# One program block, residual sums on TensorE, and a new order in time mixing for a decoder layer on eight cores

## The chip, the cores and the metric

The kernel runs on one Trainium2 chip, on all 8 of its cores (two dies of four). Each core computes one of 8 sequences of 128 positions by 256 channels. The cores share no data, so the metric, device microseconds of the slowest core, is the time of the core that happens to take longest. On a core there are five engines, each with its own program: TensorE (PE, with PEld its weight loads), VectorE (DVE), ScalarE (ACT), GpSimd (POOL) and SyncE (SP), which here only issues transfers. Engines wait for each other on semaphores.

## The reference

A layer in three parts, each followed by a residual sum and a layer norm without learned factors:

```python
x = layernorm(x + gated_delta_attention(x))      # 16 key heads, 32 value heads, w_out 4096 x 256
x = layernorm(x + wkv(time_decay, time_first, k=x, v=ctx))
x = layernorm(x + top4_of_32_experts(x) + shared_small_chunks(x))

def wkv_step(aa, bb, pp, k, v):                  # per channel, over 128 positions
    ww = u + k;  q = max(pp, ww)
    e1 = exp(pp - q);  e2 = exp(ww - q)
    y = (e1 * aa + e2 * v) / (e1 * bb + e2)
    ww2 = pp + w;  q2 = max(ww2, k)
    e1b = exp(ww2 - q2);  e2b = exp(k - q2)
    return (e1b * aa + e2b * v, e1b * bb + e2b, q2), y
```

## The kernel before, in words

**Attention** is one program block (`attention`, from L226). What each engine does is a list of named pieces (`PE_ORDER`, `DVE_ORDER` and so on, L84 to L108), followed piece by piece. The last pieces are the eight output projections `o0` to `o7` (L542): each adds four products of 128x128 by 128x256, in full fp32, into one PSUM bank, `outbank`. `o0` stands some 35 us before the end of the block, `o7` is its last work. After `o7` VectorE adds the residual to the bank (L875), and then all engines meet at the block's end (L229) and start the second block.

**Mixing and experts** is the second block (`mix_and_experts`, from L1052). A layer norm (L1005) is five steps on VectorE, with one power on GpSimd in their midst (L1018): statistics, their aggregate, epsilon, the power, and the scaling of `acc`. TensorE transposes the result (L1161) and ScalarE copies it out as `key`. TensorE then multiplies without use, to keep its clock up (`keep_clock`, 12 products at L1163, 4 at L1168, one at L1173).

Time mixing runs along the free axis with `tensor_tensor_scan`: a running maximum `pp` (L1278), four differences, four clampings, four exponentials on ScalarE (L1234 to L1238), the scans `bb` (L1296) and `aa` (L1301), then numerator and denominator, the reciprocal (L1305) and the product (L1308). GpSimd makes `eb2v`, `ev` and the numerator `num` (L1386 to L1394). TensorE transposes the product back (L1166), VectorE adds the residual (L1312) and norms again; TensorE and ScalarE transpose and copy (L1171, L1242), and the router's logits follow (L1177).

**Experts.** There are 12 tiles, each a `gate` product, an `up` product, `h = silu(gate) * up * weight` on VectorE (L1365), a transposition (`turn`) and a `down` product that adds into `dbank`. The weights of `gate` and `up` are each split in a high part, which ScalarE copies out (`split_hi`, L1121), and a low part, which VectorE gets by subtraction (`split_lo`, L1130; 128x768 for the first eight tiles). A product is then three terms for each half of the channels (`TERMS`, L1022). VectorE's first four subtractions stand between steps of mixing, as `EARLY_LO` says; the others come two to a tile. Routing (L1333 to L1355) is a chain of small steps on VectorE, which the first `h` needs.

**Weights** pass through a ring of 20 slabs (`Ring`, L167): 8 in attention, and 12 more (`more_slabs`) in SBUF that attention leaves. SP issues the loads in order, each once the slab's last content is used or split.

## Time and profile before

| | |
|---|---|
| median of 3 runs | 232.38 us (231.98 to 232.67) |
| profiled execution | 231.03 us; span of its slowest core (core 4) 229.2 us |
| spans of cores 0 to 3 | 226.5, 225.4, 226.6, 227.4 us |
| spans of cores 4 to 7 | 229.2, 229.1, 229.1, 228.3 us |
| busy on core 4 | PE 194.4 us (85%), DVE 149.5 (65%), ACT 136.1 (59%), POOL 89.6 (39%) |

Core 4 has three stretches: attention to 156.2 us, mixing to about 174 us, experts to 224.7 us, and then the last norm and the store.
### The profile page before, as it was taken

To read this page: it belongs to the slowest core of one execution; us is meant where nothing else is said; L and a number is where in the kernel's file an instruction comes from. 1 tells how busy PE (TensorE), PEld (TensorE's weight loads), DVE (VectorE), ACT (ScalarE), POOL (GpSimd) and SP (SyncE) were. 2 spreads that over 40 slices of the span, in tenths; PEclk is the share of its full clock that TensorE was granted. 3 is DMA by queue.
4 is the path that set the end of the run, shared out by engine and by line. 5 is a ranking of instruction groups with operands and counts; after the bars stand their busy time and mean duration, and the time that the engine had idled before them with its cause. 6 is when DMAs were issued, how large, how long until landed. Compare 5 with 4: busy or idle time off the path is not lost. (4 is left out here: it accounts for less than half of the span.)

```text
span 229.2 us, 5074 instructions; the slowest of 8 cores (225.4 to 229.2 us)
## 1 busy us (share of the span) xinstructions
PE 194.4 (85%) x1886; PEld 166.4 (73%) x1886; DVE 149.5 (65%) x378; ACT 136.1 (59%) x334; POOL 89.6 (39%) x105
## 2 busy tenths in 40 slices
PE   3399499672996989999898989994949999999992
PEld 2399498562963567979786888883748899988881
DVE  0089989866999994597485004304987986887412
ACT  2049951379017876868989688464704666677320
POOL 4010175789980639919936943431330000000000
PEclk9999958999598899999999999998879999999997
DMA  4986699835067222262001200447999989920000
GB/s 106 306 269 239 207 286 299 352 103 176 0 212 241 102 94 97 94 179 96 4 6 44 96 0 3 121 132 196 295 311 327 292 216 308 312 110 3 0 0 23
DMA packets 11736, 35.85 MB, mean 156 GB/s; under 512 B 1984, under 2 KB 2752, under 8 KB 11456
## 3 DMA queue, kind: packets, MB, share of 16 engines
q1 hardware_dynamic: 11712, 35.53, 50.1%
q8 instruction: 15, 0.25, 0.5%
q14 instruction: 9, 0.07, 0.1%
HBM read 35.38 MB, written 0.15 MB: 155 GB/s over the span
## 5 line engine op out<-in xcount | busy, mean ns | idle before, releaser
L436 PE MATMUL bank<-xT,slabs 128*128 128x128 f32 x256 | 37.6, 315 | 3.8 <-DVE c L768 2.2
L436 PEld LDWEIGHTS bank<-xT,slabs 128*128 128x128 f32 x256 | 36.4, 229 | 5.0 <-issue 4.6
L1018 POOL TENSOR_TENSOR rstd<-rstd,powers 128x1 f32<-128x1 f32 x3 | 1.6, 546 | 58.1 <-DVE rstd L1011 58.1
L1191 PE MATMUL gbank<-wr,xr 128*128 128x384 f32 (+1 forms) x72 | 17.8, 381 | 0.5 <-DVE wr L1135 0.3
L445 PE MATMUL bank<-slabs,xT 128*128 128x512 f32 x32 | 17.9, 688 | 0.0
L906 POOL TENSOR_TENSOR Lc<-decay,c 128x512 f32<-128x512 f32 x8 | 11.1, 1381 | 16.7 <-issue 7.2
L859 DVE TENSOR_TENSOR xg<-bank,sz 128x512 f32<-128x512 f32 x8 | 5.5, 684 | 18.1 <-PE bank L532 18.1
L752 DVE SCALAR_TENSOR_TENSOR kq<-bank,pack,kq 128x127 f32<-128x127 f32 (+2 forms) x60 | 16.0, 341 | 0.7 <-ACT kq L601 0.7
L1365 DVE SCALAR_TENSOR_TENSOR h<-sg,cw,ubank 128x96 f32<-128x96 f32 (+1 forms) x48 | 12.4, 322 | 5.4 <-PE ubank L1191 5.2
L1191 PE MATMUL ubank<-wr,xr 128*128 128x384 f32 (+1 forms) x72 | 15.8, 353 | 0.0
L898 POOL TENSOR_TENSOR vv<-vv,tap_prod 128x508 f32<-128x508 f32 (+2 forms) x12 | 15.2, 1271 | 0.9
L455 PE MATMUL bank<-ones,sq 128*128 128x1 f32 x64 | 9.2, 265 | 7.3 <-ACT sq L614 7.3
L455 PEld LDWEIGHTS bank<-ones,sq 128*128 128x128 f32 x64 | 9.3, 219 | 8.2 <-ACT sq L614 7.6
L894 POOL TENSOR_TENSOR tap_prod<-rawv,pack 128x508 f32<-128x508 f32 (+2 forms) x12 | 12.6, 1054 | 6.7 <-ACT vv L601 5.9
L550 PE MATMUL outbank<-slabs,Y 128*128 128x256 f32 x64 | 15.0, 385 | 0.0
L1191 PEld LDWEIGHTS gbank<-wr,xr 128*128 128x128 f32 x72 | 13.0, 188 | 2.0 <-DVE wr L1135 0.6
L1135 DVE TENSOR_TENSOR wr<-more_slabs,wr 128x768 fp32r<-128x768 f32 (+1 forms) x12 | 12.1, 1045 | 3.3 <-ACT wr L1128 3.3
L1191 PEld LDWEIGHTS ubank<-wr,xr 128*128 128x128 f32 x72 | 13.0, 188 | 1.0
L1257 ACT ACTIVATE hT<-hbank 128x384 f32<-128x384 f32 (+1 forms) x12 | 6.3, 526 | 12.3 <-PE hbank L1199 12.3
L1210 PE MATMUL dbank<-more_slabs,hT 128*128 128x256 f32 x56 | 13.2, 379 | 0.0
L1135 DVE TENSOR_TENSOR wr<-slabs,wr 128x768 fp32r<-128x768 f32 (+1 forms) x12 | 12.3, 1043 | 1.3 <-ACT wr L1128 1.3
L550 PEld LDWEIGHTS outbank<-slabs,Y 128*128 128x128 f32 x64 | 11.7, 190 | 1.9 <-issue 0.4
(192 smaller groups left out, 466.7 us busy)
## 6 DMA issues: line engine op xcount, KB each, us to landing
slabs<-in_weights SPq DMA_DIRECT2D x36, 512.0 KB, 6.4
slabs<-in_weights SPq DMA_DIRECT2D x12, 384.0 KB, 4.1
more_slabs<-in_weights SPq DMA_DIRECT2D x12, 384.0 KB, 9.5
more_slabs<-in_weights SPq DMA_DIRECT2D x8, 512.0 KB, 9.6
decay<-decay_rows SPq DMA_DIRECT2D x2, 1024.0 KB, 11.2
pack<-in_pack SPq DMA_DIRECT2D x1, 224.5 KB, 7.6
xT<-in_xT SPq DMA_DIRECT2D x1, 128.0 KB, 2.4
val<-in_ctxT SPq DMA_DIRECT2D x1, 128.0 KB, 9.7
```

The costliest lines, as they stand in the source:

```text
L436: last = mm(out[:, a * S:a * S + S], w[:, k, a * P:a * P + P], xT[:, k, :], start=(k == 0), stop=(k == KT - 1))
L445: last = mm(out[:], xT[:, k, :], w[:, k, :], start=(k == 0), stop=(k == KT - 1))
L455: last = mm(out[:, x * HG + b:x * HG + b + 1], sq[:, g % 2, b, x, :], ones[:], start=True, stop=True)
L550: last = mm(outbank[:, 0:D], Y[:, g % 2, p, :], w[:, p, :], start=(g == 0 and p == 0), stop=(g == NG - 1 and p == PG - 1))
L752: v.scalar_tensor_tensor(at, rows[:, a, 0:S - d], convw[:, x, g, a, TAPS - 1 - d:TAPS - d], at, ALU.mult, ALU.add).then_inc(step, 1)
L894: gp.tensor_tensor(tap_prod[:, :, d:], source(x, g)[:, :, 0:S - d], w.to_broadcast([P, TILES, S - d]), ALU.mult).then_inc(step, 1)
L898: gp.tensor_tensor(at, at, tap_prod[:, :, d:], ALU.add).then_inc(step, 1)
L906: gp.tensor_tensor(three(Lc[:, g % 2]), three(decay[:, g]), c[:, g * PG:(g + 1) * PG].unsqueeze(2).to_broadcast([P, PG, S]), ALU.mult).the ...
L1135: nc.vector.tensor_tensor(wr[1][:, at, 0:n], ring.take(dve, kind, c), wr[0][:, at, 0:n], ALU.subtract).then_inc(ring.split[kind], 1)
L1191: last = mm(bank[c % 2][:, 0:n], xr[x][:, k, :], w[y][:, k, :], start=(k == 0 and x == y), stop=(k == KT - 1 and x == 1))
L1210: last = mm(dbank[:, 0:D], hT[:, c % 2, i * P:i * P + P], w[:, i, :], start=(c == 0 and i == 0), stop=(c == NT - 1 and i == n - 1))
L1365: last = v.scalar_tensor_tensor(h[:, c % 2, at], sg[:, c % 2, at], cw[:, c * EXPERTS + e:c * EXPERTS + e + 1], ubank[c % 2][:, at], ALU.mu ...
```

## The change

- **One block.** `build` opens one program block and `outbank`, and both functions put their code in it. The meeting at the first block's end goes; SP, ACT, POOL (and DVE, as it did) wait for the last of attention's output projections instead. The semaphores of both parts live side by side. The bank `tbank` goes, and `hbank[0]` takes its place.
- **Residual sums on TensorE.** Identity times `acc` is added in the bank itself: ahead of `o0`'s products, ahead of the mixing's transposition, and ahead of the first `down`. The mixing's result is put there by a product with the identity (accumulating) in place of a transposition. The three additions on VectorE go, and each norm reads its bank.
- **Mixing's chain.** `eb2v` moves from GpSimd to VectorE; `aa` comes ahead of `den`; the exponential of `eb2` comes first and each has its own signal; reciprocal and product are cut in two halves of 128 columns, and TensorE takes each half by itself; GpSimd's `num` waits until `den` is summed.
- **Weight subtractions.** Those of the second and third weight slab (`SPLITS[1]`, `SPLITS[2]`) are cut in halves. The second slab's stand behind the clampings and behind the product with the reciprocal; the third's, which stood whole behind that product, stand between the second norm's aggregate and epsilon and behind that norm. The first and the fourth stay whole and where they were.
- **First expert product.** Its terms are sorted so that those of the high part come first, and TensorE waits for the low part only ahead of the last two.

```diff
             pe.wait_ge(y_ev, g + 1)
             if g == 0:
...
+                pe.wait_ge(acc_loaded, 16)
+                mm(outbank[:, 0:D], ident, acc[:], start=True, stop=False)
...
             dve.wait_ge(ring.used["o"], NG)
-            dve.wait_ge(acc_loaded, 16)
-            v.tensor_tensor(acc[:], acc[:], outbank[:, 0:D], ALU.add).then_inc(out_added, 1)
-            dve.wait_ge(out_added, 1)
...
+def layer_norm(v, dve, acc, total, stats, mv, rstd, ln, done, meanwhile=lambda: None):
+
+    v.bn_stats(stats[:], total).then_inc(ln, 1)
     dve.wait_ge(ln, done + 1)
     v.bn_aggr(mv[:], stats[:]).then_inc(ln, 1)
+    meanwhile()
     dve.wait_ge(ln, done + 2)
     v.tensor_scalar(rstd[:], mv[:, 1:2], LN_EPS, None, ALU.add).then_inc(ln, 1)
     dve.wait_ge(ln, done + 4)
-    v.tensor_scalar(acc[:], acc[:], mv[:, 0:1], rstd[:], ALU.subtract, ALU.mult).then_inc(ln, 1)
+    v.tensor_scalar(acc[:], total, mv[:, 0:1], rstd[:], ALU.subtract, ALU.mult).then_inc(ln, 1)
...
+            mm(dbank[:, 0:D], ident, acc[:], start=True, stop=False)
             keep_clock(WARM_MIX)
-            pe.wait_ge(y_step, 1)
             for k in range(KT):
-                last = tr(dbank[:, k * P:k * P + P], num[:, k, :], ident)
+                pe.wait_ge(y_step, k + 1)
+                last = mm(dbank[:, k * P:k * P + P], num[:, k, :], ident, start=False, stop=(k == KT - 1))
...
-            keep_clock(1)
+            mm(dbank[:, 0:D], ident, acc[:], start=True, stop=False)
...
-            pe.wait_ge(x_lo, 1)
+            pe.wait_ge(x_hi, 1)
...
+                first = SPLITS[0] == (kind, c)
+                terms = sorted(((k, x, y) for k in range(KT) for x, y in TERMS), key=lambda z: (first and z[1], z[0]))
+                for m, (k, x, y) in enumerate(terms):
+                    if first and x and not terms[m - 1][1]:
+                        pe.wait_ge(x_lo, 1)
...
-            dve.wait_ge(summed, 1)
-            layer_norm(v, dve, acc, stats, mv, rstd, ln, LN1)
+            layer_norm(v, dve, acc, dbank[:, 0:D], stats, mv, rstd, ln, LN1, lambda: split_lo(dve, *SPLITS[2], (0,)))
...
-            pool.wait_ge(exps, 1)
-            gp.tensor_tensor(eb2v[:, :, 1:], eb2[:, :, 1:], val[:], ALU.mult).then_inc(eb2v_done, 1)
-            pool.wait_ge(exps, 2)
+            pool.wait_ge(exps, 3)
             gp.tensor_tensor(ev[:], e2[:], val[:], ALU.mult).then_inc(ev_done, 1)
-            pool.wait_ge(exps, 3)
-            pool.wait_ge(scan_done, SCANS - 1)
+            pool.wait_ge(exps, 4)
+            pool.wait_ge(scan_done, SCANS)
```

VectorE in time mixing, from the last clamping to the second norm's scaling. The lines are each kernel's own; `wr` is the low part of a weight slab, `e` is `e1` or `e2`. Before:

```order
L1292 TENSOR_SCALAR e<-ediff 128x256
L1135 TENSOR_TENSOR wr<-slabs,wr 128x768
L1296 SCALAR_TENSOR_TENSOR bb<-eb 128x258
L1299 TENSOR_TENSOR den<-e,bb 128x256
L1301 SCALAR_TENSOR_TENSOR aa<-eb,eb2v 128x258
L1303 TENSOR_TENSOR den<-den,e 128x256
L1305 RECIPROCAL den<-den 128x256
L1308 TENSOR_TENSOR num<-num,den 128x256
L1135 TENSOR_TENSOR wr<-slabs,wr 128x768
L1312 TENSOR_TENSOR acc<-acc,dbank 128x256
L1007 BN_STATS stats<-acc 128x6
L1009 BN_AGGR mv<-stats 128x2
```

Changed:

```order
L1292 TENSOR_SCALAR e<-ediff 128x256
L1130 TENSOR_TENSOR wr<-slabs,wr 128x384
L1296 TENSOR_TENSOR eb2v<-eb,val 128x2x128
L1298 SCALAR_TENSOR_TENSOR bb<-eb 128x258
L1300 SCALAR_TENSOR_TENSOR aa<-eb,eb2v 128x258
L1303 TENSOR_TENSOR den<-e,bb 128x256
L1305 TENSOR_TENSOR den<-den,e 128x256
L1308 RECIPROCAL den<-den 128x128 x2
L1312 TENSOR_TENSOR num<-num,den 128x128 x2
L1130 TENSOR_TENSOR wr<-slabs,wr 128x384
L1003 BN_STATS stats<-dbank 128x6
L1005 BN_AGGR mv<-stats 128x2
```

`eb2v` now stands on VectorE, `aa` ahead of both steps of `den`, reciprocal and product are halved, the addition is gone, and three halves of 384 columns stand in place of two whole subtractions in and behind the chain; the scaling of `acc` follows the last row.

TensorE from the join to the first expert product, before:

```order
L1149 UNCONDITIONAL_BRANCH
L1161 MATMUL tbank<-const,acc 128x128 x2
L1157 MATMUL gbank<-step_w,const 128x256 x12
L1166 MATMUL dbank<-const,num 128x128 x2
L1157 MATMUL gbank<-step_w,const 128x256 x4
L1171 MATMUL tbank<-const,acc 128x128 x2
L1157 MATMUL gbank<-step_w,const 128x256
L1177 MATMUL hbank<-gate,x2T 128x32 x2
L1191 MATMUL gbank<-wr,xr 128x384 x6
```

Changed:

```order
L1147 UNCONDITIONAL_BRANCH
L1159 MATMUL hbank<-const,acc 128x128 x2
L1161 MATMUL dbank<-acc,const 128x256
L1155 MATMUL gbank<-step_w,const 128x256 x12
L1165 MATMUL dbank<-const,num 128x128 x2
L1155 MATMUL gbank<-step_w,const 128x256 x4
L1170 MATMUL hbank<-const,acc 128x128 x2
L1172 MATMUL dbank<-acc,const 128x256
L1176 MATMUL hbank<-gate,x2T 128x32 x2
L1193 MATMUL gbank<-wr,xr 128x384 x6
```

One of the two branches at the join is left, and two products of `acc` with the identity are new: one ahead of the twelve idle products, one in place of the single idle product.

## Rows read from the trace of the kernel before

**Rows 1.** Windows of core 4: busy us, then clock, DMA share, GB/s.
```profile
169.00:170.00 1.00, 0.90 (x3) 0.82 (x4) 1.00 (x3) 0.00 (x0) 0.00 (x0) 0.50 1.06 332
...
202.00:210.00 8.00, 8.00 (x41) 6.68 (x40) 6.56 (x11) 5.09 (x8) 0.00 (x0) 1.00 0.07 26
```

**Rows 2.** Timeline, core 4, join: start us, us, engine, line, operation, [idle<-releaser].
```profile
152.61 3.62 PE L550 MATMUL outbank<-slabs,Y 128*128 128x256 f32 x16
...
156.27 0.42 DVE L875 TENSOR_TENSOR acc<-acc,outbank 128x256 f32<-128x256 f32 x1 [7.99 <-PE outbank L550]
...
157.24 0.43 DVE L1007 BATCH_NORM_STATS2 stats<-acc 128x6 f32<-128x256 f32 x1 [0.55 <-PEq L229]
...
159.20 0.69 PE L1161 MATMUL tbank<-const,acc 128*128 128x128 f32 x2 [2.97 <-DVE acc L1013]
...
160.44 0.70 DVE L1278 TENSOR_TENSOR_SCAN pp<-step_w,key 128x258 f32<-128x258 f32 x1 [0.43 <-ACT key L1230]
```

**Rows 3.** Query of line 229, the first block's end: DVE's own event.
```profile
L229 DVEq EVENT_SEMAPHORE  x1: 21/21/21, 157.1 to 157.1; - x1
```

**Rows 4.** Timeline, core 4, inside time mixing, DVE and POOL.
```profile
163.03 0.95 DVE L1135 TENSOR_TENSOR wr<-slabs,wr 128x768 fp32r<-128x768 f32 x1
...
163.65 1.42 POOL L1386 TENSOR_TENSOR eb2v<-eb,val 128x256 f32<-128x256 f32 x1 [4.95 <-ACT eb L1235]
...
163.90 0.69 DVE L1296 TENSOR_TENSOR_SCAN bb<-eb 128x258 f32<-128x258 f32 x1
...
164.70 0.65 DVE L1299 TENSOR_TENSOR den<-e,bb 128x256 f32<-128x256 f32 x1
...
165.03 0.91 POOL L1388 TENSOR_TENSOR ev<-e,val 128x256 f32<-128x256 f32 x1
...
165.27 1.22 DVE L1301 TENSOR_TENSOR_SCAN aa<-eb,eb2v 128x258 f32<-128x258 f32 x1
...
166.41 0.39 DVE L1303 TENSOR_TENSOR den<-den,e 128x256 f32<-128x256 f32 x1
...
166.64 0.71 POOL L1391 TENSOR_TENSOR num<-e,aa 128x256 f32<-128x256 f32 x1 [0.70 <-DVE aa L1301]
...
166.84 1.75 DVE L1305 RECIPROCAL den<-den 128x256 f32<-128x256 f32 x1
...
168.63 0.42 DVE L1308 TENSOR_TENSOR num<-num,den 128x256 f32<-128x256 f32 x1
```

**Rows 5.** Timeline, core 4, mixing's result to the experts.
```profile
169.10 0.69 PE L1166 MATMUL dbank<-const,num 128*128 128x128 f32 x2 [2.90 <-DVE num L1308]
...
170.28 0.43 DVE L1007 BATCH_NORM_STATS2 stats<-acc 128x6 f32<-128x256 f32 x1
...
171.78 0.41 DVE L1013 TENSOR_SCALAR acc<-acc,mv,rstd 128x256 f32<-128x256 f32 x1 [0.67 <-POOL rstd L1018]
...
174.19 0.19 DVE L1333 COPY hit<-hbank 128x32 f32<-128x32 f32 x1
...
179.51 1.31 PE L1191 MATMUL gbank<-wr,xr 128*128 128x384 f32 x6 [0.32 <-DVE wr L1135]
```

**Rows 6.** Timeline of core 5, whose clock was full there.
```profile
169.31 0.44 PE L1166 MATMUL dbank<-const,num 128*128 128x128 f32 x2 [1.36 <-DVE num L1308]
...
172.00 0.41 DVE L1013 TENSOR_SCALAR acc<-acc,mv,rstd 128x256 f32<-128x256 f32 x1 [0.67 <-POOL rstd L1018]
...
174.05 0.19 DVE L1333 COPY hit<-hbank 128x32 f32<-128x32 f32 x1
```

**Rows 7.** Timeline, core 4, TensorE behind the first output projection.
```profile
124.67 0.66 PE L539 MATMUL bank<-const,xg 128*128 128x128 f32 x4 [0.82 <-POOL xg L352]
```

**Rows 8.** Timeline, core 4, the end.
```profile
224.74 0.42 DVE L1371 TENSOR_TENSOR acc<-acc,dbank 128x256 f32<-128x256 f32 x1 [4.93 <-PE dbank L1210]
```

**Rows 9.** The page's transfers: KB each, median us from issue to landing.
```profile
slabs<-in_weights SPq DMA_DIRECT2D x36, 512.0 KB, 6.4
...
xT<-in_xT SPq DMA_DIRECT2D x1, 128.0 KB, 2.4
```

More of the change, by code:

```diff
@@ L223, with attention @@
 GATE_STEPS = 17
-def attention(nc, acc, const, powers, ring, mix, t):
+def attention(nc, block, whole, outbank, acc, const, powers, ring, mix, t):
     ctx = ExitStack()
@@ L1049, with mix_and_experts @@
 ROUTE_END = ROUTE_LARGE + 2
-def mix_and_experts(nc, acc, const, powers, ring, mix, t):
+def mix_and_experts(nc, block, whole, outbank, acc, const, powers, ring, mix, t):
     ctx = ExitStack()
@@ L1059, in sem @@
         def sem(name):
-            return ctx.enter_context(nc.semaphore(name))
+            return whole.enter_context(nc.semaphore(name))
         R = S + 1
@@ L1128, in split_hi, with split_lo @@
             nc.scalar.activation(wr[0][:, at, 0:slab_width(kind, c)], slab, ACT.Copy).then_inc(w_hi, 1)
-        def split_lo(dve, kind, c):
+        def split_lo(dve, kind, c, halves=(0, 1)):
             at, m = split_place(kind, c)
@@ L1134, in split_lo @@
             dve.wait_ge(w_hi, m + 1)
-            nc.vector.tensor_tensor(wr[1][:, at, 0:n], ring.take(dve, kind, c), wr[0][:, at, 0:n], ALU.subtract
-                                    ).then_inc(ring.split[kind], 1)
+            cols = slice(n * halves[0] // 2, n * (halves[-1] + 1) // 2)
+            last = nc.vector.tensor_tensor(wr[1][:, at, cols], ring.take(dve, kind, c)[:, cols], wr[0][:, at, cols],
+                                           ALU.subtract)
+            if halves[-1] == 1:
+                last.then_inc(ring.split[kind], 1)
         LN1, LN2, LN3 = LN_STEPS, 2 * LN_STEPS, 3 * LN_STEPS
@@ L1188, in inner @@
                 wait_count(pe, read, c - 1)
-                for k in range(KT):
-                    for x, y in TERMS:
-                        last = mm(bank[c % 2][:, 0:n], xr[x][:, k, :], w[y][:, k, :], start=(k == 0 and x == y),
-                                  stop=(k == KT - 1 and x == 1))
+                first = SPLITS[0] == (kind, c)
[3 more added lines that the diff above has]
+                        pe.wait_ge(x_lo, 1)
+                    last = mm(bank[c % 2][:, 0:n], xr[x][:, k, :], w[y][:, k, :], start=(m == 0), stop=(m == len(terms) - 1))
                 last.then_inc(ring.used[kind], 1)
@@ L1292, in _ @@
             v.tensor_scalar(e1[:], ediff[:], -1.0, 0.0, ALU.mult, ALU.min).then_inc(args_done, 1)
[L1293 to L1294 removed]
+            split_lo(dve, *SPLITS[1], (0,))
+            dve.wait_ge(mix.loaded, 16 * mix.nload)
             dve.wait_ge(exps, 1)
+            v.tensor_tensor(eb2v[:, :, 1:], eb2[:, :, 1:], val[:], ALU.mult).then_inc(eb2v_done, 1)
+            dve.wait_ge(exps, 2)
             v.tensor_tensor_scan(flat(bb), flat(eb1), flat(eb2), 0.0, ALU.mult, ALU.add).then_inc(scan_done, 1)
[L1297 removed]
+            dve.wait_ge(eb2v_done, 1)
+            v.tensor_tensor_scan(flat(aa), flat(eb1), flat(eb2v), 0.0, ALU.mult, ALU.add).then_inc(scan_done, 1)
+            dve.wait_ge(exps, 4)
             dve.wait_ge(scan_done, 6)
             v.tensor_tensor(den[:], e1[:], bb[:, :, 0:S], ALU.mult).then_inc(scan_done, 1)
[L1300 to L1302 removed]
+            dve.wait_ge(scan_done, 8)
             v.tensor_tensor(den[:], den[:], e2[:], ALU.add).then_inc(scan_done, 1)
             dve.wait_ge(scan_done, SCANS)
[L1305 to L1310 removed]
+            for k in range(KT):
+                v.reciprocal(den[:, k], den[:, k]).then_inc(scan_done, 1)
+            for k in range(KT):
+                dve.wait_ge(scan_done, SCANS + 1 + k)
+                dve.wait_ge(num_step, 2)
+                v.tensor_tensor(num[:, k], num[:, k], den[:, k], ALU.mult).then_inc(y_step, 1)
+            split_lo(dve, *SPLITS[1], (1,))
             dve.wait_ge(y_tr, 1)
[L1312 to L1314 removed]
+            layer_norm(v, dve, acc, dbank[:, 0:D], stats, mv, rstd, ln, LN1, lambda: split_lo(dve, *SPLITS[2], (0,)))
             count = [0]
@@ L1325, in _ @@
             spread = lambda x: x.to_broadcast([P, NE])
-            for kind, i in SPLITS[EARLY_LO[2]:EARLY_LO[3]]:
-                split_lo(dve, kind, i)
+            split_lo(dve, *SPLITS[2], (1,))
+            split_lo(dve, *SPLITS[3])
             dve.wait_ge(x_ev, 1)
@@ L1370, in _ @@
             dve.wait_ge(ring.used["down"], NT)
-            v.tensor_tensor(acc[:], acc[:], dbank[:, 0:D], ALU.add).then_inc(summed, 1)
-            dve.wait_ge(summed, 2)
-            layer_norm(v, dve, acc, stats, mv, rstd, ln, LN2)
+            layer_norm(v, dve, acc, dbank[:, 0:D], stats, mv, rstd, ln, LN2)
         @block.gpsimd
@@ L1406, in build @@
         mix = Mix(ctx, nc)
-        attention(nc, acc, const, powers, ring, mix, t)
-        mix_and_experts(nc, acc, const, powers, ring, mix, t)
+        outbank = ctx.enter_context(nc.psum_tensor("outbank", [P, 512], F32))
+        block = ctx.enter_context(nc.Block())
+        attention(nc, block, ctx, outbank, acc, const, powers, ring, mix, t)
+        mix_and_experts(nc, block, ctx, outbank, acc, const, powers, ring, mix, t)
 def masks():
```

52 lines of the change are left out of this document (16 added, 36 removed).

## The prediction, made before the changed kernel ran

> **What bounds the kernel now.** I read the windows first, to see which stretch runs at the pace of which engine; then the timeline of each stretch that the change touches, following the one event that each engine waits for; then the same timeline on another core, to tell the clock from the work. In the experts TensorE is busy through whole windows at the full clock, while the transfers are nearly over [rows 1]: the stage is TensorE's, so what starts it earlier ends it earlier. Between attention's last product and the experts the order is the other way round. One thread runs from engine to engine, and most of it is VectorE: join [rows 2], scans, reciprocal and product [rows 4], second norm and routing [rows 5]. TensorE's products in there keep its clock up and nothing waits for them unless they overrun. Even the experts' first tiles hang on VectorE: the third gate product starts at 179.51, released by a weight subtraction [rows 5], behind a chain of routing, first `h` and subtraction that begins with the copy of the logits at 174.19. So I sum what the change does to the time of that copy, and add the end.
>
> **The join.** Attention's last products end at 156.23 (152.61 + 3.62), the addition starts 0.04 later, the statistics start at 157.24 [rows 2]. Without addition and meeting they could start at 156.27, a gain of 0.97. One branch is still there, and now behind the wait. Its cost has no row of its own; between the meeting's event at 157.1 and the statistics lies at most 0.14 [rows 2, 3], so I take 0.13 and a gain of **0.84**. The bounds are 0.97 and 0.42, the addition alone, if the 0.55 of idle time stays. SP, ACT and POOL start earlier by the same, and nothing waits for them there.
>
> **The first transposition.** On core 4 it took 0.69 for two at the low clock; on core 5 the same pair at the full clock took 0.44 [rows 2, 6]. TensorE's idle time ahead of it falls from 2.97 to about 2.1, so the clock, 0.50 in such a place [rows 1], may not have fallen. Gain 0 to 0.25, taken **0.12**. The added product with `acc` stands behind it, 0.45 at the full clock (3.62 for eight [rows 2]), and pushes only idle products.
>
> **Mixing's chain.** Counted from `pp` at 160.44 [rows 2], the subtraction starts at 2.59, `bb` at 3.46, the reciprocal at 6.40, the product at 8.19 [rows 4]. Two steps there are longer than their kind: `den` 0.65 against 0.39 for the next sum, `aa` 1.22 against 0.69 for `bb`, each over the time in which GpSimd multiplies (163.65 to 165.07, 165.03 to 165.94). The change takes GpSimd's `eb2v` away but leaves `ev`. The subtraction's row is 0.95, but the next step starts after 0.87 (163.03 to 163.90): rows overlap by some 0.08. So I estimate 0.34 from issue to issue for a step of 0.42, 0.65 for a scan (0.69, and some time for a wait), and 0.44 for half a subtraction. Changed: half 2.59 to 3.03, `eb2v` to 3.37, `bb` to 4.02, `aa` to 4.67, `den` to 5.01, its sum with the gap of a wait to 5.43, the reciprocals with their gap 1.79 to 7.22. The exponentials are no limit, since `eb2`'s argument now comes first. Somewhere in the run, most likely in the gap ahead of `den`'s second step, `ev` comes in and holds VectorE once; I price it as `aa` was held, 1.22 - 0.69 = 0.53. So the product starts at 7.75 instead of 8.19: **0.44**. Bounds: 0.97 if `ev` never holds VectorE, and 0.06 if it holds it for its whole 0.91. GpSimd's `num` and the sum behind it take 0.71 each [rows 4] and are hidden under 1.79 of reciprocals.
>
> The Trainium skill says in "SBUF — State Buffer", section "Who interferes with whom", that a VectorE instruction with two SBUF inputs and a GpSimd instruction that reads SBUF exclude each other, for the whole instruction, and that one with a single SBUF input does not. The trace agrees: both stretched steps have two SBUF inputs, and the reciprocal, with one, keeps 1.75 beside GpSimd's `num`. By that rule VectorE waits for the whole of `ev`; at the 0.71 of an undisturbed row the gain here would be 0.26 and not 0.44, by the row of `aa` it is 0.44.
>
> **From the product to the statistics.** Before, 1.65 (168.63 to 170.28 [rows 4, 5]): the product, its transposition, then the addition, which also waited for a whole subtraction. Changed: halves at 0 and 0.20, the second done at 0.45, its product on TensorE about 0.40 with the signals on both sides (half of 0.44 or 0.69 and its latency [rows 5, 6]), statistics at 0.90 to 1.05; VectorE's half subtraction ends at 0.84, ahead of that. Gain 0.60 to 0.75, taken **0.70**.
>
> **The second norm.** Half a subtraction now stands ahead of epsilon, and GpSimd's power and the scaling wait behind it: a loss of **0.44**, all of it in line. From the scaling to the logits' copy core 4 took 2.41 (171.78 to 174.19 [rows 5]) and core 5 2.05 (172.00 to 174.05 [rows 6]). The difference is the clock: at 0.50 [rows 1] the four idle products overran the scaling. A shorter chain leaves TensorE idle for less than the 2.90 of now, so I take **0.15** of the 0.36 as gained. Behind the scaling VectorE now has 0.33 (0.41 - 0.08) + 0.44 + 0.87 + 0.34 = 1.98 of work ahead of the copy, just inside 2.05: no loss.
>
> **The first expert product** starts some 0.15 earlier by its sorted terms. I count nothing: the third gate product waits for VectorE anyway [rows 5].
>
> **The end.** The last addition goes, 0.42 [rows 8]: **0.42**.
>
> **Attention.** The product ahead of `o0` costs 0.45. Behind `o0` TensorE waited 0.82 for GpSimd [rows 7], which hides it: 0. Without that cover, 0.45 lost.
>
> **Norms out of PSUM.** Six reads come out of a bank instead of SBUF. An addition with one input from a bank took 0.42, one without 0.39 [rows 2, 4]: up to 0.18 lost, taken **0.10**.
>
> **The sum.** -0.84 - 0.12 - 0.44 - 0.70 + 0.44 - 0.15 - 0.42 + 0.10 = -2.13. The profiled execution, 231.03 with a span of 229.2 and 1.8 around it, becomes 228.9. It was 1.35 under the median of the runs; I carry the difference over: 232.38 - 2.13 = 230.25, said as 230.2. All best ends together give -3.3 (229.1), all worst ones -0.5 (231.9).
>
> **The rivals.**
> *GpSimd gets no turn in the run of VectorE's steps*, and `ev` ends early or late without holding it. For it speaks that `bb` ran undisturbed at 0.69 while GpSimd's `eb2v` was waiting [rows 4]; against it, that there is a gap ahead of `den`'s sum. Then 0.53 more is gained: 229.7.
> *The experts wait for weights.* TensorE is there 1.7 earlier, the transfers start 0.84 earlier; if they were the limit, 0.9 is lost: 231.1. Against it: in the window from 202 on the transfers are at 0.07 while TensorE is full [rows 1], so the last weights lie there long before use.
> *The change does not do what it says at its two ends*: the idle time at the join stays and the product ahead of `o0` is uncovered on the slowest core. Then 0.42 is gained at the join, and 0.45 lost: 231.1. For it speaks that every engine still takes a branch there.
> *Slower: the code behind the branch is not there.* The place is the join on VectorE, whose wait for the last product now stands ahead of the branch. If the code has to be fetched then, over queues that are full, the price lies between a transfer on empty queues, 2.4, and the median slab on full ones, 6.4 [rows 9]; at 4.4, put on top of the sum, the time is 234.7. It decides from 2.1 on. Against it: behind the meeting, after the same kind of branch, the statistics started within 0.14 [rows 2, 3].
>
> The Trainium skill says in "Runtime: NRT & Kernel Launch", section "Instruction fetch mechanics", that a taken branch to a page that isn't held forces a fetch before the engine goes on. The start within 0.14 of the event shows no such fetch in this trace; by the rule the time would be the fourth rival's, by the row it is the forecast.
>
> **How the numbers follow.** Forecast 0.62, the first rival 0.15, weights 0.06, ends 0.12, fetch 0.05. The likeliest is 230.2. The range 228.8 to 231.5 holds the centres of the first four with some 0.3 to 0.4 for terms that miss and the runs' own spread; fetch and the far ends, less than 0.2 together, are left out. Under 0.3% (0.7 us) a measurement of this kernel can't be told from no change. Faster by more: nearly all of the forecast and first rival, most of the second and third, 0.87; within: the weak ends of these, 0.08; slower 0.05.
>
> **What the changed profile would show.** Statistics about 0.17 after attention's last product (right), or over 0.5 (join wrong). From `pp` to the first half product 7.2 (no hold), 7.75 (forecast) or over 8. One step of VectorE there longer than its kind by about 0.5, and only one. From there to the second norm's statistics about 1.0. A norm of 1.9 instead of 1.5 from statistics to scaling. From scaling to the logits' copy 2.05, or 2.4 where the clock was at its lower level. From that copy to the third gate product still 5.3. If that last stretch shrinks, or attention's last product is late by 0.5, or TensorE idles among the experts for weights, the prediction is wrong in its frame and not only in a size.

## The result, and the profile after

Over 22 runs of each the changed kernel took 231.7 us in the median, the kernel before 233.8. The ratio is 0.990, with a 95% interval of 0.987 to 0.993. Put on the 232.38 of the runs shown ahead of the prediction, that is 230.0. Some executions, of any kernel, are disturbed (cores of one die at a lower clock, the time some per cent longer); medians contain them and ratios leave them out, so the two can differ, and where too few others are left there is no ratio. The changed kernel ran again in a later session of 12 runs: 231.2, ratio 0.996 (0.990 to 1.001). So the size of the gain, by time alone, is known to about half a per cent.

The stages are known far better, as below. In the following table E is the end of attention's last product on each core, and each stage is the mean over the eight cores of the profiled execution. A stage ends where the next begins.

| stage | before | after | after, second profile |
|---|---|---|---|
| E itself, from the span's start | 154.99 | 156.36 | 154.12 |
| E to first statistics | 1.01 | 0.22 | 0.22 |
| statistics to scaling | 1.50 | 1.50 | 1.50 |
| scaling to `pp` | 1.61 | 1.65 | 1.72 |
| `pp` to first product `num` x `den` | 8.19 | 7.73 | 7.73 |
| product to second statistics | 1.66 | 1.21 | 1.11 |
| statistics to scaling | 1.50 | 1.84 | 1.84 |
| scaling to logits' copy | 2.19 | 2.60 | 2.35 |
| copy to third gate product | 5.33 | 5.32 | 5.32 |
| third gate product to last product | 45.20 | 45.15 | 45.18 |
| last product to the output's issue | 2.42 | 2.10 | 2.10 |
| all behind E | 70.61 | 69.32 | 69.08 |

So the part of the program that the change touches became 1.3 and 1.5 shorter, not 2.13. E is another matter. It lies between 151.5 and 160.7 from core to core in the two profiles of after, and between 152.9 and 156.5 in the one of before. Averaged over the eight cores, and over the runs that the later session's ratio rests on, the span was 228.2 us before (12 runs) and 226.6 changed (9 runs): 1.6 less, with a 95% interval of 0.9 to 2.2. That is what the stages give, so E takes part in the scatter and has no clear part in the gain.

The timeline of the changed kernel's core 4 follows, at the place of [rows 2] (start us, us, engine, line, operation, [idle<-releaser]):

```profile
149.68 3.62 PE L549 MATMUL outbank<-slabs,Y 128*128 128x256 f32 x16
...
153.53 0.43 DVE L1003 BATCH_NORM_STATS2 stats<-outbank 128x6 f32<-128x256 f32 x1 [8.19 <-PE outbank L549]
...
155.03 0.54 DVE L1010 TENSOR_SCALAR acc<-outbank,mv,rstd 128x256 f32<-128x256 f32 x1 [0.67 <-POOL rstd L1015]
...
155.62 0.44 PE L1159 MATMUL hbank<-const,acc 128*128 128x128 f32 x2 [2.33 <-DVE acc L1010]
...
156.62 0.70 DVE L1278 TENSOR_TENSOR_SCAN pp<-step_w,key 128x258 f32<-128x258 f32 x1 [0.18 <-ACT key L1229]
```

The products end at 153.30, and the statistics start at 153.53. TensorE still idles 2.33 ahead of the transposition, but here at the full clock (0.44 for the pair). The scaling that reads the bank has grown from 0.41 to 0.54. The same core inside time mixing, at the place of [rows 4]:

```profile
159.21 0.55 DVE L1130 TENSOR_TENSOR wr<-slabs,wr 128x384 fp32r<-128x384 f32 x1
159.68 0.42 DVE L1296 TENSOR_TENSOR eb2v<-eb,val 128x256 f32<-128x256 f32 x1
160.02 0.69 DVE L1298 TENSOR_TENSOR_SCAN bb<-eb 128x258 f32<-128x258 f32 x1
160.62 1.16 DVE L1300 TENSOR_TENSOR_SCAN aa<-eb,eb2v 128x258 f32<-128x258 f32 x1
161.70 0.39 DVE L1303 TENSOR_TENSOR den<-e,bb 128x256 f32<-128x256 f32 x1
162.13 0.42 DVE L1305 TENSOR_TENSOR den<-den,e 128x256 f32<-128x256 f32 x1
162.59 1.76 DVE L1308 RECIPROCAL den<-den 128x128 f32<-128x128 f32 x2
164.35 0.49 DVE L1312 TENSOR_TENSOR num<-num,den 128x128 f32<-128x128 f32 x2
...
159.92 1.31 POOL L1386 TENSOR_TENSOR ev<-e,val 128x256 f32<-128x256 f32 x1 [4.93 <-ACT e L1237]
```

One step is longer than its kind, and only one: `aa`, 1.16. GpSimd's `ev` starts at 159.92, within the run of VectorE's steps, and ends at 161.23: both are stretched. Now core 5, from mixing's result to the logits, at the place of [rows 6], and two of its windows (busy us of PE, PEld, DVE, ACT and POOL, then clock, DMA share, GB/s):

```profile
172.11 0.71 PE L1165 MATMUL dbank<-const,num 128*128 128x128 f32 x4 [3.02 <-DVE num L1312]
172.66 3.43 PE L1155 MATMUL gbank<-step_w,const 128*128 128x256 f32 x8
...
174.70 0.54 DVE L1010 TENSOR_SCALAR acc<-dbank,mv,rstd 128x256 f32<-128x256 f32 x1 [0.67 <-POOL rstd L1015]
...
175.88 0.57 PE L1170 MATMUL hbank<-const,acc 128*128 128x128 f32 x2
...
177.60 0.19 DVE L1334 COPY hit<-hbank 128x32 f32<-128x32 f32 x1
```

```profile
172.00:174.00 2.00, 1.89 (x8) 1.67 (x9) 1.83 (x7) 0.00 (x0) 0.00 (x0) 0.71 1.03 292
174.00:176.00 2.00, 2.00 (x6) 1.44 (x6) 1.33 (x4) 0.00 (x0) 0.55 (x1) 0.50 0.91 287
```

Here is what ate part of the gain. The scaled result is in SBUF at 175.24, but TensorE starts its transposition at 175.88, since the four idle products before it run at half the clock: the granted clock is 0.50, which is 1.2 GHz of 2.4, and they last 3.43. From scaling to copy this core takes 2.90. Cores 4 to 7 of this profile take 2.86 to 2.90; in the second profile cores 2 and 7 take 2.90 and 2.82, and all the others 2.18.

The two ends are the last places, core 5, at the places of [rows 7, 8]:

```profile
126.43 0.70 PE L547 MATMUL outbank<-acc,const 128*128 128x256 f32 x2
126.97 1.89 PE L549 MATMUL outbank<-slabs,Y 128*128 128x256 f32 x8
129.15 0.66 PE L536 MATMUL bank<-const,xg 128*128 128x128 f32 x4 [0.29 <-POOL xg L349]
...
228.15 0.43 DVE L1003 BATCH_NORM_STATS2 stats<-dbank 128x6 f32<-128x256 f32 x1 [4.93 <-PE dbank L1209]
...
229.63 0.54 DVE L1010 TENSOR_SCALAR acc<-dbank,mv,rstd 128x256 f32<-128x256 f32 x1 [0.65 <-POOL rstd L1015]
```

TensorE's wait for `xg` was 0.40 to 0.83 on the eight cores before (0.82 in [rows 7]) and is 0.29 here: the added product lay in it. So it is on 12 of the 16 cores of the two profiles (0.27 to 0.39 left). On the other four no such wait is left, so there the product may have cost something; how much was not measured.

### The profile page after: what moved, and what is told of

Its sections match the earlier page's. It is cut to its first block, busy times and chain, and to the rows that moved or that the text cites. A ratio compares the mean times of both kernels' runs of the same rounds, so it can differ in the third digit from the quotient of the medians.

```text
span 232.3 us, 5080 instructions; the slowest of 8 cores (224.9 to 232.3 us)
## 1 busy us (share of the span) xinstructions
PE 197.3 (85%) x1892; PEld 168.4 (72%) x1892; DVE 147.5 (63%) x380; ACT 136.2 (59%) x334; POOL 88.6 (38%) x104
## 4 chain that ended last, share of the span: by engine, by line
PE 30%; issue 29%; DVE 18%; DMA 9%; POOL 6%; ACT 6%; SPq 1%; POOLq 0%; DVEq 0%; ACTq 0%
PE outbank L549 5%; PE bank L442 4%; DMA decay<-decay_rows 4%; DVE kq L751 3%; PE bank L433 3%; DMA pack<-in_pack 3%; PE bank L529 2%; DVE decay L775 2%; DMA decay_rows<-decT 2%; PE bank L461 2%; ACT squares L676 2%; POOL vv L894 2%; DVE prod L819 2%; POOL tap_prod L890 1%; PE bank L510 1%
## 5 line engine op out<-in xcount | busy, mean ns | idle before, releaser
L433 PE MATMUL bank<-xT,slabs 128*128 128x128 f32 x256 | 37.1, 313 | 4.1 <-DVE c L767 3.1
L433 PEld LDWEIGHTS bank<-xT,slabs 128*128 128x128 f32 x256 | 35.7, 226 | 5.7 <-issue 5.6
L442 PE MATMUL bank<-slabs,xT 128*128 128x512 f32 x32 | 17.4, 670 | 0.0
L452 PEld LDWEIGHTS bank<-ones,sq 128*128 128x128 f32 x64 | 11.0, 252 | 8.8 <-ACT sq L613 7.6
L452 PE MATMUL bank<-ones,sq 128*128 128x1 f32 x64 | 10.7, 289 | 7.3 <-ACT sq L613 7.3
L1130 DVE TENSOR_TENSOR wr<-slabs,wr 128x768 fp32r<-128x768 f32 (+2 forms) x14 | 12.4, 912 | 1.3 <-ACT wr L1122 1.3
```

Source lines behind the costliest of these rows:

```text
L433: last = mm(out[:, a * S:a * S + S], w[:, k, a * P:a * P + P], xT[:, k, :], start=(k == 0), stop=(k == KT - 1))
L442: last = mm(out[:], xT[:, k, :], w[:, k, :], start=(k == 0), stop=(k == KT - 1))
L452: last = mm(out[:, x * HG + b:x * HG + b + 1], sq[:, g % 2, b, x, :], ones[:], start=True, stop=True)
L1130: last = nc.vector.tensor_tensor(wr[1][:, at, cols], ring.take(dve, kind, c)[:, cols], wr[0][:, at, cols], ALU.subtract)
```

## The experiments

The first theory was: the terms of the sum are right, and the rest of it was given back at one place, four idle products that overrun at the low clock. Its rivals were that the gain of the first runs is chance, that GpSimd's `ev` does not hold VectorE, and that the half subtraction in the second norm costs more than it brings. "All behind E" is the sum of the stages as in the table.

**The changed kernel again.** No edit.

> The changed kernel once more, beside the kernel before, for the spans of all cores. Theory A (the rows): between attention's last product and the third gate product the changed kernel is 0.9 us shorter on average over the cores, and 0.3 us shorter at the end, so 1.2 us in all, ratio 0.995. Theory B (the runs so far): the ratio is 0.990, 2.4 us, so over 1 us must come from a place that these rows do not cover, attention or its luck. B is told by attention's end on the eight cores of this profile against those of before.

Measured: 231.2 in the median, ratio 0.996 (0.990 to 1.001), all behind E 69.08. Every stage repeats to 0.03 but those that hold TensorE's clock: scaling to `pp`, product to statistics, scaling to copy. So these are what differs from one execution to the next behind E, by 0.24 in the sum. The rest of the spread is E.

**One block, and nothing else.**

The block that each of the two functions opened goes, one is opened around both, and SP, ACT and POOL wait for attention's last product by a line of their own. The addition on VectorE stays.

```diff
-        block = ctx.enter_context(nc.Block())
...
+            sp.wait_ge(ring.used["o"], NG)
...
+            act.wait_ge(ring.used["o"], NG)
...
+            pool.wait_ge(ring.used["o"], NG)
...
+        block = ctx.enter_context(nc.Block())
```

> The kernel before with one program block alone: the meeting at attention's end goes, the addition on VectorE and all else stay. Theory A: the statistics start 0.65 to 0.7 us after attention's last product instead of 1.01 (0.04, the addition 0.42, a branch of 0.18 as in the changed kernel), a gain of 0.35 us, ratio 0.9985, which a measurement can hardly tell from none. Theory B: the one block also moves something inside attention, and the gain is about 1.4 us, ratio 0.994.

Measured: 245.6 in the median of 13 runs (231.7 to 253.1), ratio 0.998 (0.991 to 1.005). The join took 0.70 on every core instead of 1.01. Timeline of core 4:

```profile
153.82 0.42 DVE L872 TENSOR_TENSOR acc<-acc,outbank 128x256 f32<-128x256 f32 x1 [8.00 <-PE outbank L547]
154.48 0.43 DVE L1004 BATCH_NORM_STATS2 stats<-acc 128x6 f32<-128x256 f32 x1 [0.24 <-DVE acc L872]
```

The meeting of the engines was worth 0.31 and the addition on VectorE with its wait another 0.48 (0.70 to 0.22). The 0.24 between the two rows holds the wait for the addition and the branch; the branch alone can't be over 0.24. All behind E was not shorter, 70.65 against 70.61: scaling to copy took 2.60 instead of 2.19, on two cores 3.32 and 3.36. A gain of 0.31 vanished in the clock.

**Mixing's chain alone**, with whole subtractions and everything else as before.

Parts of its edit, TensorE's wait for each half and the moves of `eb2v` and `aa`:

```diff
-            pe.wait_ge(y_step, 1)
             for k in range(KT):
+                pe.wait_ge(y_step, k + 1)
                 last = tr(dbank[:, k * P:k * P + P], num[:, k, :], ident)
...
+            v.tensor_tensor(eb2v[:, :, 1:], eb2[:, :, 1:], val[:], ALU.mult).then_inc(eb2v_done, 1)
...
+            dve.wait_ge(eb2v_done, 1)
+            v.tensor_tensor_scan(flat(aa), flat(eb1), flat(eb2v), 0.0, ALU.mult, ALU.add).then_inc(scan_done, 1)
...
-            gp.tensor_tensor(eb2v[:, :, 1:], eb2[:, :, 1:], val[:], ALU.mult).then_inc(eb2v_done, 1)
```

> The kernel before with mixing's chain alone rearranged (eb2v on VectorE, aa ahead of den, reciprocal and product in halves, the numerator behind den); whole subtractions, the addition and both blocks stay. Theory A: from pp to the first half product the time is 0.44 longer than the changed kernel's 7.73, since a whole subtraction stands ahead, so 8.15 against 8.19 before: nothing gained there; and the result's addition still waits for a whole subtraction. Ratio 1.000. Rival: the rearrangement itself saves 0.5 us, and the half subtraction is worth nothing.

Measured: ratio 1.000 (0.995 to 1.005); `pp` to product 8.14, product to statistics 1.73. Without halved subtractions the new order of the chain gains 0.05, and its rows (core 4) say why:

```profile
164.58 0.42 DVE L1298 TENSOR_TENSOR eb2v<-eb,val 128x256 f32<-128x256 f32 x1
164.92 0.69 DVE L1300 TENSOR_TENSOR_SCAN bb<-eb 128x258 f32<-128x258 f32 x1
165.52 1.16 DVE L1302 TENSOR_TENSOR_SCAN aa<-eb,eb2v 128x258 f32<-128x258 f32 x1
...
164.43 1.70 POOL L1392 TENSOR_TENSOR ev<-e,val 128x256 f32<-128x256 f32 x1 [4.81 <-ACT e L1238]
```

`aa` was 1.16 here too, beside an `ev` that lasted 1.70. So of the chain's 0.46 in the changed kernel 0.41 comes from the half subtraction (8.14 to 7.73).

**Fifteen idle products instead of twelve ahead of mixing's result.**

```diff
-WARM_MIX, WARM_NORM = 12, 4
+WARM_MIX, WARM_NORM = 15, 4
```

> The changed kernel with 15 idle products instead of 12 ahead of the mixing's result. In the changed kernel TensorE idles for 3.0 us there on the cores with a full clock, the clock falls at or just behind the result's products, and the four idle products behind them overrun the scaling by up to 0.7 us (scaling to the logits' copy 2.90 instead of 2.18). Theory A: with 1.3 us more of work the gap is 1.7, the clock stays, the stretch from scaling to the copy is 2.2 on most cores and from the product to the statistics 1.1 on all: 0.5 us better than the changed kernel, ratio to before 0.993 where the changed one has 0.995. Rival: the clock has nothing to do with it, and the stretch stays at 2.9.

Measured: ratio 0.989 (0.984 to 0.993). Core 5:

```profile
160.15 6.64 PE L1155 MATMUL gbank<-step_w,const 128*128 128x256 f32 x30
168.51 0.71 PE L1165 MATMUL dbank<-const,num 128*128 128x128 f32 x4 [1.73 <-DVE num L1312]
169.06 1.89 PE L1155 MATMUL gbank<-step_w,const 128*128 128x256 f32 x8
171.70 0.44 PE L1170 MATMUL hbank<-const,acc 128*128 128x128 f32 x2 [0.75 <-DVE acc L1010]
```

TensorE idles 1.73 instead of 3.02 and keeps its clock: the four products take 1.89, the transposition waits 0.75 for its data instead of coming late. Scaling to copy is 2.18 and product to statistics 1.09 on all eight cores. All behind E is 68.86, 0.22 to 0.46 under the two profiles of the changed kernel. That is what the clock took, shown by taking it back. The gain is small beside the interval of the ratio, so the stages carry this verdict and not the time. The gap ahead of the result was 1.73 or less on all eight cores.

**One idle product instead of four behind the result.**

```diff
-WARM_MIX, WARM_NORM = 12, 4
+WARM_MIX, WARM_NORM = 12, 1
```

> The changed kernel with 1 idle product instead of 4 behind the mixing's result. Theory A: on cores where the clock falls around that result the four products take 3.4 us and hold up the transposition; with one they take under 0.9, and scaling to the logits' copy falls from 2.90 to about 2.5 (the transpositions, the product with acc and the logits at the low clock) though the clock is low for longer, so the first gate products may run at it and the stretch from the copy to the third gate product grow beyond 5.32. On cores with a full clock nothing changes, 2.18. Rival: the transposition is late for another reason, and stays at 2.90.

Measured: 230.78 in one run, but from E to the end of the last product 67.82, against 67.23 and 66.97 of the changed kernel. I had expected 2.18 from scaling to copy on cores with a full clock; all eight took 2.57 to 2.88. Nothing overruns, but TensorE now idles for 1.62 to 2.04 ahead of the transposition, the low clock comes there or just behind it on every core, and on some it goes on into the experts: copy to third gate product took 5.33 to 6.95. Core 6 is the worst:

```profile
170.46 0.44 PE L1170 MATMUL hbank<-const,acc 128*128 128x128 f32 x2 [2.04 <-DVE acc L1010]
...
172.24 2.27 PE L1193 MATMUL gbank<-wr,xr 128*128 128x384 f32 x6
174.31 2.12 PE L1193 MATMUL ubank<-wr,xr 128*128 128x384 f32 x6
176.23 2.07 PE L1193 MATMUL gbank<-wr,xr 128*128 128x384 f32 x6
178.13 1.20 PE L1193 MATMUL ubank<-wr,xr 128*128 128x384 f32 x6
```

Three groups of six products take 2.07 to 2.27 instead of 1.2. So the four overrunning products are the cheaper of the two evils; the cure is not to lose the clock ahead of them.

**`ev` on VectorE**, between `den`'s two steps, and off GpSimd.

```diff
             v.tensor_tensor(den[:], e1[:], bb[:, :, 0:S], ALU.mult).then_inc(scan_done, 1)
+            v.tensor_tensor(ev[:], e2[:], val[:], ALU.mult).then_inc(ev_done, 1)
             dve.wait_ge(scan_done, 8)
             v.tensor_tensor(den[:], den[:], e2[:], ALU.add).then_inc(scan_done, 1)
...
-            pool.wait_ge(exps, 3)
-            gp.tensor_tensor(ev[:], e2[:], val[:], ALU.mult).then_inc(ev_done, 1)
```

> The changed kernel with ev on VectorE instead of GpSimd, all else as it is. Theory A (GpSimd's product holds VectorE's steps that have two SBUF inputs): without it aa's row is 0.69 and not 1.16, den and the reciprocals are as long as before, and the chain from pp to the first half product is 7.5 to 7.6. Rival (the scan aa is long by itself, because it follows at once on another scan, or because its operands differ): aa stays at 1.16 and the chain grows to 8.05.

Measured: 232.54 in one run, which is too few to tell a time; `pp` to product 7.48 on all cores, within 0.01. Core 4:

```profile
164.68 0.68 DVE L1300 TENSOR_TENSOR_SCAN aa<-eb,eb2v 128x258 f32<-128x258 f32 x1
165.26 0.41 DVE L1303 TENSOR_TENSOR den<-e,bb 128x256 f32<-128x256 f32 x1
165.58 0.42 DVE L1304 TENSOR_TENSOR ev<-e,val 128x256 f32<-128x256 f32 x1
165.91 0.42 DVE L1306 TENSOR_TENSOR den<-den,e 128x256 f32<-128x256 f32 x1
```

`aa` is back at 0.68 once GpSimd has nothing to do beside it, so the 0.48 were GpSimd's hold, and the rival that it gets no turn is refuted. On VectorE, `ev` lies partly in a gap: between the starts of `den`'s two steps are 0.65 here and 0.43 in the changed kernel (161.70 to 162.13), so it costs 0.22. 0.48 less 0.22 is 0.26, and the chain is 0.25 shorter.

**The third slab's subtraction whole, behind the second norm.**

```diff
-            layer_norm(v, dve, acc, dbank[:, 0:D], stats, mv, rstd, ln, LN1, lambda: split_lo(dve, *SPLITS[2], (0,)))
-            split_lo(dve, *SPLITS[2], (1,))
+            layer_norm(v, dve, acc, dbank[:, 0:D], stats, mv, rstd, ln, LN1)
+            split_lo(dve, *SPLITS[2])
```

> The changed kernel with the third slab's subtraction whole behind the second norm, and nothing between aggregate and epsilon. Theory A: statistics to scaling falls from 1.84 to 1.50, but behind the scaling VectorE then has 0.46 + 0.87 + 0.87 + 0.34 = 2.54 of work ahead of the logits' copy, where 2.18 was the limit with a full clock: the two together 4.04 instead of 4.02, nothing gained or lost on cores with a full clock, and up to 0.3 gained where the clock was low (2.90 is then the limit in both). Rival: the half subtraction in the norm is a plain loss, and 0.34 come back on every core.

Measured: 231.11 in one run. The norm was 1.51 instead of 1.84 and scaling to copy 2.53 instead of 2.18 where the clock was full: 4.04 against 4.02, a wash. All behind E is 69.20, between the two profiles of the changed kernel. On two cores the clock was low, and neither gained the 0.3 that I had expected at the most. Core 2 took 5.83 from product to copy, where such cores of the changed kernel take 5.80 to 5.84. Core 1 took 6.82:

```profile
163.90 1.23 PE L1165 MATMUL dbank<-const,num 128*128 128x128 f32 x4 [3.03 <-DVE num L1312]
164.91 3.62 PE L1155 MATMUL gbank<-step_w,const 128*128 128x256 f32 x8
168.33 0.63 PE L1170 MATMUL hbank<-const,acc 128*128 128x128 f32 x2
```

Its scaling was at 166.66, and the transposition came 1.67 after it: an earlier scaling helps nothing while TensorE is busy with idle products at the low clock. This core took 3.71 from scaling to copy. Its four idle products ran at the low clock to their end (3.62); that this was the subtraction's doing is not shown by one core.

**Both improvements together**: fifteen idle products and `ev` on VectorE.

> The changed kernel with 15 idle products ahead of the mixing's result, and with ev on VectorE between the two steps of den instead of on GpSimd. Theory A: both gains add. From pp to the first half product 7.73 - 0.47 (aa at 0.69 instead of 1.16) + 0.26 to 0.34 (ev as one more step of VectorE, partly in the gap of a wait) = 7.5 to 7.6; from the third stretch on as in the kernel with 15 idle products: scaling to the logits' copy 2.18 on all cores. Attention's last product to the third gate product 21.4 on average, 1.6 less than before. Ratio to before 0.991. Rival: the hold moves to another pair of steps, and 7.7 stays.

Measured: ratio 0.985 (0.979 to 0.991); lowest run 227.7. All behind E is 68.58, 2.03 under before. It ran again:

> Edit: none against the combined version (fifteen idle products, e times v on VectorE), run again beside the version with ten more idle products in attention, for its time and its share of low clock on the same chip. Expected: stages behind attention as in its first run within 0.03 us (chain 7.49, scaling to logits' copy 2.18 on all cores), ratio to before 0.980 to 0.992.

Measured: 229.7 in the median of 6 runs, ratio 0.986 (0.978 to 0.994), all behind E 68.56. This version beats the kernel before in both sessions, and the changed kernel by 0.50 to 0.76 in the stages.

**More idle products in attention.** What moves E? Over the eighty core traces of the first ten profiled executions it goes with the time that TensorE spent at the lower clock before 150 us: 0.49 us per us, correlation 0.82. I took it that the long gaps of attention lose the clock, and filled two of them in the version with both improvements. The cuts of `PE_ORDER` are:

```diff
-ss0@2 ss1@1 ...  v4@1 ss5@5
+ss0@2 fill0 fill0 fill0 fill0 ss1@1 ...  v4@1 fill0 fill0 fill0 fill0 fill0 fill0 ss5@5
```

> Edit: the combined version (fifteen idle products, e times v on VectorE) with ten idle products of 128x256 more on TensorE in attention: four ahead of the second group's sum of squares (the gap of 2.98 us at 25.97 in that version's trace) and six ahead of the sixth group's (the gap of 4.33 us at 52.63). Theory: attention's end varies with the time that TensorE spends at the lower clock, and these two gaps are where it falls; then the time at the lower clock before 150 us shrinks on most cores, attention's last product comes 1 to 2 us earlier in the mean over the cores, and the time falls to 0.975 to 0.985 of before. Rival: the low stretches start in other gaps or are not set by the program's own gaps (all cores share power), then attention's end stays at 154 to 156 in the mean and the ratio stays at 0.985 to 0.990. From attention's end on, all stages as in the combined version in both cases.

Measured: 243.9 in the median of 6 runs, the two lowest 232.8 and 233.0, and no ratio. Mean E was 158.28. The gap of 4.33 was still there, and six products stood in line where there had been no gap, since I had put them ahead of the wrong group. Core 2:

```profile
52.87 1.86 PE L452 MATMUL bank<-ones,sq 128*128 128x1 f32 x8 [4.33 <-ACT sq L613]
62.14 2.76 PE L567 MATMUL outbank<-xT 128*128 128x256 f32 x12
```

So they went to the right place:

```diff
-kq7@1 ss4@0 ...  v4@1 fill0 fill0 fill0 fill0 fill0 fill0 ss5@5
+kq7@1 fill0 fill0 fill0 fill0 fill0 fill0 ss4@0 ...  v4@1 ss5@5
```

> Edit: the combined version with ten idle products of 128x256 in attention as in the run before, but the six of them ahead of the fifth group's sum of squares, where the gap of 4.33 us at 52 lies. In the run before they stood ahead of the sixth group's, in no gap: the trace shows them at 61.51 for 2.76 us in line, the gap at 52.24 unchanged, and attention's last product 3.20 us later in the mean over the cores (158.28 against 155.08). Theory: the gaps set the clock; with both filled, the time at the lower clock before 100 us shrinks and attention's last product comes 1 to 2 us earlier than 155.08. Rival one: the clock is lost elsewhere, the last product stays at 154 to 156. Rival two: filled gaps draw more power, one die runs at a lower granted clock in most executions as in the run before (four of six), and the median is over 240 us whatever the gaps give.

Measured: 232.1 in the median, so not the second rival; ratio 0.994 (0.989 to 0.999), mean E 154.87 against 154.30 and 155.08 without them. Core 2:

```profile
49.17 2.75 PE L567 MATMUL outbank<-xT 128*128 128x256 f32 x12
53.65 1.05 PE L452 MATMUL bank<-ones,sq 128*128 128x1 f32 x8 [1.73 <-ACT sq L613]
61.08 2.02 PE L433 MATMUL bank<-xT,slabs 128*128 128x128 f32 x16 [2.77 <-DVE kq L751]
```

The sums of squares keep their clock now (1.05 instead of 1.86), and the mean granted clock rose from 0.89 to 0.93 between 20 and 50 us and from 0.84 or 0.86 to 0.91 between 50 and 80. But the next product waits for VectorE's `kq`, and what TensorE saves it spends in waiting. My theory falls: the time at the lower clock goes with E, but more clock in these two gaps does not bring E forward. What sets E stays open. Runs of 241 us and more, of which the second rival spoke, came in 3 of these 12 runs and in 4 of 6 of the version before it, and in none of the other 33 runs of the same two sessions; in other sessions they came without the added products too, so whether these cause them is not shown.

## Why the prediction was right, and where it missed

The forecast stood at 230.2 and the ratio gives 230.0 in one session, 231.3 in the other. Its own sum was 2.13, and the stages show 1.29 and 1.53. So the direction and the thread were right, and the sum was too large by 0.8 and 0.6. Step by step:

| step | predicted | measured (two profiles) |
|---|---|---|
| join | -0.84 | -0.79 |
| first transposition, with the first scaling from a bank | -0.12, part of +0.10 | +0.04, +0.11 |
| mixing's chain | -0.44 | -0.46 |
| product to statistics | -0.70 | -0.45, -0.55 |
| second norm | +0.44 | +0.34 |
| scaling to copy, with the second scaling from a bank | -0.15, part of +0.10 | +0.41, +0.16 |
| copy to third gate, experts | 0 | -0.06, -0.03 |
| end, with the third scaling from a bank | -0.42, part of +0.10 | -0.32 |

*The join* is right. Its branch costs at most 0.18, the 0.22 that remain less the 0.04 from the last product to the old addition [rows 2], and nothing was fetched: the rival "code behind the branch" did not happen on any of 16 core traces. The Trainium skill's rule in "Runtime: NRT & Kernel Launch", section "Instruction fetch mechanics", that a taken branch to a page that isn't held forces a fetch, is not put to the test by this, since none of these traces shows a page that was missing.

*The chain* came out at 7.73 against 7.75, though not in every part as told. I had put the hold in the gap ahead of `den`'s second step; it fell on `aa`, between the two scans. The price, taken from `aa` before (0.53), was 0.48. The rows tell how it is made up: `aa` ends 0.55 after `ev` in the kernel before (166.49 and 165.94 [rows 4]), in the changed one (161.78 and 161.23), and in the one with the chain alone (166.68 and 166.13, by an `ev` of 1.70 from 164.43 that outlasted two of VectorE's steps at their usual 0.42 and 0.69). So `ev` waits through VectorE's steps until it gets in between two of them, and then the next waits until it is done. That is the exclusion for whole instructions in the Trainium skill's "SBUF — State Buffer", section "Who interferes with whom", and it holds in both directions. What I drew from it beside the forecast, a hold of GpSimd's whole 0.71, was too much: `aa`'s row begins before it needs the data, and only 0.48 were added.

*Product to statistics* is the first miss in size: 1.09 to 1.10 at the full clock, against a range of 0.90 to 1.05, and 1.47 and 1.61 on the two cores whose clock had fallen. There the pair took 1.09 and 1.22 instead of 0.71. I had priced the products by rows of transpositions of two halves at once; four passes, each half behind its own wait, take longer.

*Scaling to copy* is the step that failed. I wrote that a shorter chain leaves TensorE idle for less than the 2.90 of now, and so counted 0.15 as gained. The sixteen cores of the two profiles fall into two halves without exception. On eight the twelve idle products took 5.34, at the full clock throughout; TensorE then idled 3.01 or 3.02, and the next four took 3.08 to 3.58. On the other eight a part of the twelve ran at the low clock, and they took 6.29 to 7.03; TensorE idled 1.33 to 1.70, and the next four took 1.89. So the idle time depends less on the chain, which lost 0.46, than on the clock of the products ahead of it, which moves it by 1.3 to 1.7. The eight cores of the first half had gained up to 0.25 at the first transposition by the clock [rows 2, 6]; from product to copy they then take 5.80 to 5.84 where the others take 5.11 or 5.12, and lose 0.7. The kernel before had this loss too, but smaller. On four of its cores TensorE idled 2.88 to 4.04, the next four products took 3.03 to 3.25, and product to copy took 5.35 to 5.58; on the other four these were 1.31 to 2.36, 1.89, and 5.21. So the change did not bring the low clock to this place. It found it there and made it dearer, from at most 0.37 a core to 0.7; which of its parts did that is not shown. With fifteen idle products it is 2.18 on every core, which is 2.05 [rows 6] and 0.13 for the scaling out of the bank.

*Norms out of PSUM* are a second term that was mis-sized. They were priced by an addition, 0.03 for each read. The statistics took 0.43 from either, but each scaling took 0.54 instead of 0.41 [rows 5]. That is 0.13 in line in each of three norms, 0.39 and not 0.10. So the miss of 0.84 in the first profile is made up of 0.29 here, 0.25 in product to statistics, 0.43 in scaling to copy without its 0.13 (0.28 and not -0.15), 0.05 at the join, and some hundredths elsewhere, less 0.10 for a cheaper half subtraction; in the second profile scaling to copy has 0.18 of it (0.03 and not -0.15).

*The end* is right apart from that: 0.42 less 0.13 would be 0.29, and 0.32 was measured. The experts did not wait for weights. *Attention* is right on 12 of 16 cores, where the product ahead of `o0` lies in the wait for `xg`, and open on four. The prediction had named an end of attention that is late by 0.5 as a sign that its frame is wrong. In the first profile E is 1.37 late in the mean, in the second 0.87 early. One version moves by more than the sign allows from one execution to the next, so the sign can't tell; the mean spans of many runs (1.6 less) speak for the frame. The far ends of the range were also added up a little wrong: the worst ends as given make -0.4 and not -0.5.

That the time agreed better than the sum is luck, in E and in the runs: the stages, put on 232.38, would give 230.9 to 231.1, the two ratios give 230.0 and 231.3, and the first ratio's interval alone spans 1.4 us.

## What to carry to other kernels

Where one engine's thread sets the pace and TensorE only keeps its clock up with idle products, each shortening of the thread, and each change of the clock ahead of them, moves the gap that the clock depends on: count the idle products again with the change, for the fast case, in which they end earliest. Moving an operation from GpSimd to VectorE gained next to nothing here (0.05) while a second one stayed there and met VectorE's steps; look which step of the neighbour grows. And when the runs scatter by more than the change is worth, compare stage by stage on all eight cores from a common event on: here the stages without a clock in them repeated to 0.03 us.

## What the runs showed of the hardware

- A scaling of 128x256 that reads a PSUM bank took 0.54 us, out of SBUF 0.41; the batch statistics took 0.43 from both, an addition with one input from the bank 0.42 against 0.39.
- A GpSimd multiplication of 128x256 took 0.68 to 0.73 us beside reciprocals, and 0.90 to 1.70 beside VectorE's steps with two inputs in SBUF; the step of VectorE that it met grew from 0.68 to 1.16.
- In the two profiles of the changed kernel, after 3.01 or 3.02 us of idle time the next four idle products ran at the lower clock, wholly or in part, on 8 of 8 cores (3.08 to 3.58 us); after 1.33 to 1.70 us of it on 0 of 8 (1.89 us). In the kernel before it was 4 of 4 cores after 2.88 to 4.04 us (3.03 to 3.25) and 0 of 4 after 1.31 to 2.36 (1.89). Both kinds occur side by side in one execution of one program.
- With two gaps of attention filled, the granted clock there rose by 0.04 to 0.07, and the end of attention did not come earlier.
